# Four tiles for x between the parts, a tile for every layernorm, a new order of the parts, and the last pair's back half by sequences

### Which function is being tuned?

```python
x = x + 0.5 * ffn(layernorm(x))        # "ffn1"
x = x + block(layernorm(x))            # "attn", "gelu"
x = x + 0.5 * ffn(layernorm(x))        # "ffn2"

def ffn(x):      # w_gate, w_up (384, 128), w_down (128, 384): int32 times 1/127
    return (silu(x @ wg.T) * (x @ wu.T)) @ wd.T

def block(x):    # 16 heads of 8, rotary Q and K
    h = layernorm(x) * norm1_w + norm1_b
    x = x + attention(h) @ wo.T * ls1  # token t sees s when 0 <= t - s < 125
    h2 = layernorm(x) * norm2_w + norm2_b
    f = gelu(h2 @ w1.T + b1) @ w2.T + b2
    return x + f * ls2
```

### What does the change do?

x1 (after ffn1) and x2 (after the block) have four tiles each in place of two, so that their writers wait for pair i - 4 and not i - 2. The normalised input xn and its transposed halves hT are separate for each of the four layernorms. The integer weights are loaded into a tile that the attention uses only later. All lists of all engines are reordered, with 51 warm matmuls in place of 96, and the banks are given out anew. For pair 15, wo, u2, the gelu part, ffn2 and the store are cut in two: an entry with "sequence 0" or "sequence 1" works on two of the four tiles, and the semaphores count both.

```diff
+DEEP = 4
...
-    (0, "warm", 14), (0, "lnT", "ffn1"), (0, "warm", 4), (0, "gate", "ffn1", 0), (0, "gate", "ffn1", 1),
-    (0, "up", "ffn1", 0), (0, "gate", "ffn1", 2),
-    (0, "up", "ffn1", 1), (0, "up", "ffn1", 2), (0, "warm", 2), (0, "down", "ffn1"), (0, "warm", 20),
-    (0, "lnT", "attn"), (0, "warm", 10), (0, "qk", 0), (1, "lnT", "ffn1"),
...
+    (0, "warm", 14), (0, "lnT", "ffn1"), (0, "warm", 4), (0, "gate", "ffn1", 0), (0, "up", "ffn1", 0),
+    (0, "gate", "ffn1", 1), (0, "up", "ffn1", 1),
+    (0, "gate", "ffn1", 2), (0, "up", "ffn1", 2), (0, "warm", 5), (1, "lnT", "ffn1"), (0, "down", "ffn1"),
+    (1, "gate", "ffn1", 0),
+    (1, "up", "ffn1", 0), (1, "gate", "ffn1", 1), (0, "warm", 14), (0, "lnT", "attn"), (1, "up", "ffn1", 1),
+    (0, "warm", 3), (1, "gate", "ffn1", 2),
+    (0, "qk", 0), (1, "up", "ffn1", 2), (0, "qk", 1), (1, "down", "ffn1"), (2, "lnT", "ffn1"), (0, "v"), (0, "max", 0, 0),
+    (2, "gate", "ffn1", 0), (2, "up", "ffn1", 0), (0, "warm", 3), (0, "max", 0, 1), (2, "gate", "ffn1", 1), (1, "lnT", "attn"),
+    (0, "max", 1, 0), (0, "nmT", 0), (2, "gate", "ffn1", 2), (2, "up", "ffn1", 1), (0, "max", 1, 1), (1, "qk", 0),
...
+    (5, "w2"), (1, "gate", "ffn1", 2), (2, "qk", 0), (1, "up", "ffn1", 2), (3, "main", 0, 0), (4, "pv", 1), (2, "qk", 1),
+    (3, "max", 1, 1), (1, "down", "ffn1"), (5, "lnT", "ffn2"), (3, "main", 0, 1), (4, "wo"), (3, "nmT", 1),
+    (5, "gate", "ffn2", 0), (0, "lnT", "ffn1"), (3, "main", 1, 0), (5, "up", "ffn2", 0), (5, "gate", "ffn2", 1),
+    (5, "gate", "ffn2", 2), (5, "up", "ffn2", 1), (3, "main", 1, 1), (5, "up", "ffn2", 2), (2, "v"), (0, "gate", "ffn1", 0),
+    (4, "lnT", "gelu"), (2, "max", 0, 0), (5, "down", "ffn2"), (0, "up", "ffn1", 0), (0, "gate", "ffn1", 1),
+    (0, "up", "ffn1", 1), (2, "max", 0, 1), (3, "pv", 0), (4, "w1", 0), (4, "w1", 1), (4, "w1", 2), (1, "lnT", "attn"),
+    (4, "w1", 3), (2, "max", 1, 0), (2, "nmT", 0),
...
-    (2, "w1", 3), (2, "w2"), (1, "pv", 1), (1, "warm", 8), (1, "wo"), (2, "lnT", "ffn2"),
-    (2, "gate", "ffn2", 0), (2, "gate", "ffn2", 1),
-    (2, "up", "ffn2", 0), (2, "gate", "ffn2", 2), (2, "up", "ffn2", 1), (2, "up", "ffn2", 2), (1, "lnT", "gelu"),
-    (2, "down", "ffn2"), (1, "w1", 0), (1, "w1", 1), (1, "w1", 2), (1, "w1", 3), (1, "w2"), (1, "warm", 20), (1, "lnT", "ffn2"),
-    (1, "warm", 4), (1, "gate", "ffn2", 0), (1, "gate", "ffn2", 1), (1, "up", "ffn2", 0),
-    (1, "gate", "ffn2", 2), (1, "up", "ffn2", 1),
-    (1, "up", "ffn2", 2), (1, "down", "ffn2"),
...
+    (2, "w1", 3), (1, "wo", "sequence 0"), (2, "w2"), (1, "pv", 1), (1, "warm", 8), (1, "wo", "sequence 1"), (2, "lnT", "ffn2"),
+    (2, "gate", "ffn2", 0), (2, "up", "ffn2", 0), (2, "gate", "ffn2", 1), (2, "gate", "ffn2", 2), (2, "up", "ffn2", 1),
+    (2, "up", "ffn2", 2), (1, "lnT", "gelu", "sequence 0"), (1, "lnT", "gelu", "sequence 1"), (2, "down", "ffn2"),
+    (1, "w1", 0, "sequence 0"), (1, "w1", 1, "sequence 0"), (1, "w1", 2, "sequence 0"), (1, "w1", 3, "sequence 0"),
+    (1, "w1", 0, "sequence 1"), (1, "w1", 1, "sequence 1"), (1, "w1", 2, "sequence 1"), (1, "w2", "sequence 0"),
+    (1, "w1", 3, "sequence 1"), (1, "w2", "sequence 1"), (1, "lnT", "ffn2", "sequence 0"),
+    (1, "gate", "ffn2", 0, "sequence 0"), (1, "gate", "ffn2", 1, "sequence 0"), (1, "lnT", "ffn2", "sequence 1"),
+    (1, "gate", "ffn2", 2, "sequence 0"), (1, "up", "ffn2", 0, "sequence 0"), (1, "up", "ffn2", 1, "sequence 0"),
+    (1, "up", "ffn2", 2, "sequence 0"), (1, "gate", "ffn2", 0, "sequence 1"), (1, "up", "ffn2", 0, "sequence 1"),
+    (1, "gate", "ffn2", 1, "sequence 1"), (1, "gate", "ffn2", 2, "sequence 1"), (1, "up", "ffn2", 1, "sequence 1"),
+    (1, "up", "ffn2", 2, "sequence 1"), (1, "down", "ffn2", "sequence 0"), (1, "down", "ffn2", "sequence 1"),
...
+HALVES = ("sequence 0", "sequence 1")
+
+
+def without_half(which):
+
+    if which and which[-1] in HALVES:
+        return tuple(which[:-1]), HALVES.index(which[-1])
+    return tuple(which), None
...
-        return max(pair * self.per + (self.per if n is None else n), 0)
+    def of(self, pair, n=None, half=None):
+        return max((pair + (half or 0)) * self.per + (self.per if n is None else n), 0)
...
-        x1 = two("x1", [P, NT, D])
+        x1 = [sb(f"x1_{n}", [P, NT, D]) for n in range(DEEP)]
         u = two("u", [P, NT, D])
         x1b = two("x1b", [P, NT, D])
-        x2 = two("x2", [P, NT, D])
+        x2 = [sb(f"x2_{n}", [P, NT, D]) for n in range(DEEP)]
...
-        xn = two("xn", [P, NT, D])
+        xn = {b: sb(f"xn_{b}", [P, NT, D]) for b in LN}
         full = {b: sb(f"full_{b}", [P, TOK]) for b in ("attn", "gelu")}
-        hT = {b: two(f"hT_{b}", [P, TOK], F32R) for b in ("ffn1", "attn", "back")}
-        for b in ("gelu", "ffn2"):
-            hT[b] = hT["back"]
+        hT = {b: two(f"hT_{b}", [P, TOK], F32R) for b in LN}
...
+        gate_i, up_i, down_i = (pT[1][:, n, 0:HID].bitcast(I32) for n in range(3))
...
-                part(pair, pair % 2, name, *which)
+                which, half = without_half(which)
+                part(pair, pair % 2, name, *which, **({} if half is None else {"h": half}))
+
+        def tiles(h):
+
+            return slice(0, NT) if h is None else slice(NT // 2 * h, NT // 2 * (h + 1))
+
+        def span(h):
+            return slice(0, TOK) if h is None else slice(T * h, T * (h + 1))
+
+        def each(h):
+            return range(NT)[tiles(h)]
...
-                    if w == "ffn1":
-                        sc.wait_ge(xt_done["attn"].sem, xt_done["attn"].of(i - 1))
-                    elif w == "gelu":
-                        sc.wait_ge(xt_done["ffn2"].sem, xt_done["ffn2"].of(i - 1))
-                    sc.wait_ge(rs_done[w].sem, rs_done[w].of(i))
-                    for t in range(NT):
-                        ins = sc.activation(xn[SIDE[w]][:, t], src[:, t], ACT.Identity, bias=shift[w][par][:, t:t + 1],
+                    sc.wait_ge(xt_done[w].sem, xt_done[w].of(i - 1))
+                    sc.wait_ge(rs_done[w].sem, rs_done[w].of(i, None, h))
+                    for t in each(h):
+                        ins = sc.activation(xn[w][:, t], src[:, t], ACT.Identity, bias=shift[w][par][:, t:t + 1],
                                             scale=by[:, t:t + 1])
...
-                    three_products(bd[BANK[name, w]][:], [z[:, w * P:(w + 1) * P] for z in w12], [z[:] for z in hT["gelu"]])\
+                    pe.wait_ge(lo_done["gelu"].sem, lo_done["gelu"].of(i, None, h))
+                    three_products(bd[BANK[name, w]][:, span(h)], [z[:, w * P:(w + 1) * P] for z in w12], [z[:, span(h)] for z in hT["gelu"]])\
...
-                        ve.wait_ge(u_done.sem, u_done.of(i - 2))
+                        ve.wait_ge(rs_u_done.sem, rs_u_done.of(i - 2))
...
-                        ve.wait_ge(u_done.sem, u_done.of(i - 2))
-                        ve.wait_ge(xb_done.sem, xb_done.of(i - 2))
+                        ve.wait_ge(u_done.sem, u_done.of(i - DEEP))
+                        ve.wait_ge(xb_done.sem, xb_done.of(i - DEEP))
+                        ve.wait_ge(xn_done["attn"].sem, xn_done["attn"].of(i - DEEP))
                         ve.wait_ge(down_done[w].sem, down_done[w].of(i))
-                        ve.tensor_tensor(x1[par][:], x_in[par][:], y, ALU.add).then_inc(x1_done.sem, 1)
+                        ve.tensor_tensor(x1[i % DEEP][:], x_in[par][:], y, ALU.add).then_inc(x1_done.sem, 1)
...
-                    ve.wait_ge(out_stored.sem, out_stored.of(i - 2))
-                    ve.wait_ge(ux_done.sem, ux_done.of(i))
-                    ve.wait_ge(w2_done.sem, w2_done.of(i))
-                    ve.tensor_tensor(x2[par][:], x1b[par][:], bd[BANK["w2",]][:].rearrange("p (t d) -> p t d", t=NT), ALU.add)\
+                    ve.wait_ge(out_stored.sem, out_stored.of(i - DEEP))
+                    ve.wait_ge(ux_done.sem, ux_done.of(i, None, h))
+                    ve.wait_ge(w2_done.sem, w2_done.of(i, None, h))
+                    ve.tensor_tensor(x2[i % DEEP][:, tiles(h)], x1b[par][:, tiles(h)], bd[BANK["w2",]][:].rearrange("p (t d) -> p t d", t=NT)[:, tiles(h)], ALU.add)\
```

More of the change, by code:

```diff
@@ L84 @@
[L84 to L88, removed]
@@ new lines @@
+    (0, "qk", 0), (1, "up", "ffn1", 2), (0, "qk", 1), (1, "down", "ffn1"), (2, "lnT", "ffn1"), (0, "v"), (0, "max", 0, 0),
+    (2, "gate", "ffn1", 0), (2, "up", "ffn1", 0), (0, "warm", 3), (0, "max", 0, 1), (2, "gate", "ffn1", 1), (1, "lnT", "attn"),
[6 rows of a table added]
+    (1, "nmT", 1), (1, "main", 1, 0), (2, "v"), (4, "lnT", "ffn1"), (1, "main", 1, 1), (4, "gate", "ffn1", 0),
+    (4, "up", "ffn1", 0), (2, "max", 0, 0), (4, "up", "ffn1", 1), (4, "gate", "ffn1", 1), (2, "max", 0, 1),
+    (0, "lnT", "gelu"), (1, "pv", 0), (0, "w1", 0), (0, "w1", 1), (0, "w1", 2), (3, "lnT", "attn"), (0, "w1", 3),
@@ L118 @@
[L118 to L122, removed]
[11 rows of a table removed]
[4 rows of a table added]
@@ new lines @@
```

(152 more changed lines are left out.)

159 lines of the change are left out of this document (62 added, 97 removed), and 138 rows, old and new, of tables (BANK, PE_FIRST, PE_LAST, PE_ORDER).

### Where does the old version spend its time?

One profiled execution on the slowest core, in us unless ns is written; L12 is line 12 of the kernel. 1 busy time (PEld: TensorE's weight loads), 2 busy tenths in 40 slices (PEclk: granted clock), 3 DMA queues, 4 the chain that ended last, 5 costly groups with the idle time before them and its releaser, 6 DMA issues.

```text
span 773.8 us, 26942 instructions
## 1 busy us (share of the span) xinstructions
PE 725.0 (94%) x10944; PEld 583.4 (75%) x10944; DVE 540.4 (70%) x1282; ACT 548.1 (71%) x975; POOL 573.1 (74%) x858
## 2 busy tenths in 40 slices
PE   7789898999999999999999999999999999889885
PEld 3467687787888787787888878788878878677663
DVE  5676866777688677777778777777867667565433
ACT  2467687878786886877787786878688587777432
POOL 3569798979687777969777787969778796886510
PEclk9999999999999999999999999999999999999999
DMA  4000100010100101010100101010010101000000
GB/s 149 15 16 29 17 19 13 2 39 7 33 13 15 31 15 29 3 36 8 31 15 16 30 2 39 6 34 11 16 30 2 29 3 25 7 21 11 15 15 15
DMA packets 55612, 16.69 MB, mean 22 GB/s; under 512 B 37696, under 2 KB 54976, under 8 KB 55488
## 3 DMA queue, kind: packets, MB, share of 16 engines
q1 hardware_dynamic: 55488, 14.95, 8.3%
HBM read 6.54 MB, written 4.19 MB: 14 GB/s over the span
## 4 chain that ended last, share of the span: by engine, by line
PE 79%; ACT 9%; DVE 9%; issue 2%; POOL 1%; DMA 0%; DVEq 0%; ACTq 0%; POOLq 0%
PE D L767 12%; PE D L683 9%; PE bx L795 8%; PE bx L823 8%; PE D L864 8%; PE bo L835 7%; PE D L685 6%; PE D L684 6%; PE D L751 4%; PE bx L719 3%; DVE nm L979 3%; ACT L675 2%; PE bx L818 2%; ACT act L675 2%; PE D L849 2%
## 5 line engine op out<-in xcount | busy, mean ns | idle before, releaser
L979 DVE TENSOR_REDUCE nm<-bx 128x8 f32<-128x512 f32 (+4 forms) x160 | 146.2, 964 | 60.3 <-PE bx L725 50.4
L565 POOL TENSOR_TENSOR psum<-psum,pT 128x368 f32<-128x368 f32 (+1 forms) x192 | 162.5, 846 | 7.5
L658 ACT ACTIVATE pT<-bx 128x1872 f32<-128x1872 f32 x64 | 111.8, 1747 | 18.9 <-PE bx L725 11.6
L767 PE MATMUL D<-wdown,act 128*128 128x128 f32 x768 | 92.8, 278 | 3.0 <-DVE act L938 2.9
L767 PEld LDWEIGHTS D<-wdown,act 128*128 128x128 f32 x768 | 89.0, 192 | 8.0 <-DVE th L931 2.9
L931 DVE SCALAR_TENSOR_TENSOR th<-th,D 128x512 f32<-128x512 f32 x96 | 64.8, 684 | 40.1 <-ACT th L641 39.8
L567 POOL TENSOR_TENSOR psum<-pT 128x128 f32<-128x128 f32 (+2 forms) x160 | 88.6, 571 | 0.0
L641 ACT ACTIVATE th<-D 128x512 f32<-128x512 f32 x96 | 55.8, 592 | 36.1 <-PE D L685 31.2
L938 DVE TENSOR_TENSOR act<-th,D 128x512 f32<-128x512 f32 x96 | 64.6, 683 | 23.7 <-PE D L685 23.2
L795 PE MATMUL bx<-kT,qblk 32*128 32x156 f32 (+3 forms) x2048 | 77.0, 287 | 1.4 <-DVE nm L979 1.4
L795 PEld LDWEIGHTS bx<-kT,qblk 32*128 32x128 f32 x2048 | 68.3, 186 | 9.1 <-issue 5.9
(11 more groups left out here) (146 smaller groups left out, 1673.3 us busy)
## 6 DMA issues: line engine op xcount, KB each, us to landing
x_in<-in_x SPq DMA_DIRECT2D x16, 256.0 KB, 2.9
vblk<-vn SPq DMA_DIRECT2D x256, 16.0 KB, 1.9
out_y<-x SPq DMA_DIRECT2D x16, 256.0 KB, 2.3
w<-in_w SPq DMA_DIRECT2D x2, 256.0 KB, 5.7
bconst<-in_bconst SPq DMA_DIRECT2D x1, 414.0 KB, 4.7
fconst<-in_fconst SPq DMA_DIRECT2D x1, 276.0 KB, 4.5
gate_i<-in_w_gate SPq DMA_DIRECT2D x1, 192.0 KB, 3.0
up_i<-in_w_up SPq DMA_DIRECT2D x1, 192.0 KB, 2.9
```

The source lines that it names most:

```text
L565: pool.tensor_tensor(to, to, p[0], ALU.add).then_inc(acc_done.sem, 1)
L658: sc.activation(pT[w][:, :, at:at + wide], bxv[:, :, 0:wide], ACT.Exp, scale=HD ** -0.5).then_inc(exp_done.sem, 1)
L767: mm = pe.matmul(to[:, t * D:(t + 1) * D], act[SIDE[w]][:, n, t * P:(t + 1) * P], wdown[:, n], start=(n == 0), stop=(n == CH - 1))
L979: ins = ve.tensor_reduce(nm[w][:, run[0]:run[-1] + 1].rearrange("p b g -> p g b"), bxv[:, :, at:at + wide * len(run)].rearrange("p g (b c) ...
```

### How long did it take before?

| | |
|---|---|
| time, median of 3 (us) | 776.76 (776.49 to 776.9) |
| the profiled execution (us) | 775.59, span 773.8 |
| granted TensorE clock, mean | 0.995 |
| TensorE matmul busy | 725.0 us, 94% |
| GpSimd / ScalarE / VectorE busy | 573.1 (74%) / 548.1 (71%) / 540.4 (70%) us |
| TensorE busy from 600 to 650 us | 48.63 of 50 us |
| TensorE busy from 650 to 700 us | 45.05 of 50 us |
| TensorE busy from 720 to 740 us | 15.25 of 20 us |
| TensorE busy from 740 us to the end | 24.13 us |

### What happened to the run time?

Faster: a run takes 0.63% less time than it did.

The changed kernel takes 771.27 us (median of four, 770.92 to 773.01) where the kernel before took 776.83; the ratio is 0.9937, 95% interval 0.9924 to 0.9951. It is faster, as forecast, but by 5.6 us and not by 12.8; the time lies at the upper end of the forecast's range (756 to 772), and the gain is less than half of the one forecast.

A forecast was written before the change was run, and what follows sets the result against it. TensorE was taken to set the time, so gains lie mainly at the two ends: 776.8 less 5 (start), 1 (middle) and 6.5 (end) gives about 764 us, range 756 to 772.

The forecast's parts named there:

- The start: First 100 us, TensorE idle 17.2 us: pair 1's gate and up products replace pair 0's waits behind fillers, winning 5 us.
- The rivals: Set in follow-ups: new tiles alone give most of 7 us (771 or less); 21 fewer start fillers alone give 772 to 774.
- The middle: Steady stretch: TensorE is busy 98.23 of 100 us, so a new order wins only 1 us.
- The other side that the forecast named: Steady stretch: new waits cost 3 to 4 us in each 100, making about 781 us; chance of slower 0.07.
- The end: Last pair, alone and cut into two sequences: 6.5 us won in all.
- sequence 1's half of w2 would run beside sequence 0's layernorm: Last pair: half of w2, 1.9 us, runs beside the first half's statistics.
- The term for the layernorm between w2 and gate: Last pair, from w2 to first gate product: 1.9 us of overlap plus 3.2 us from halved wide operations, 5.1 us won.
- The fixed cost of twice as many instructions: Last pair cut in two: each instruction's fixed cost is paid twice as often, losing about half a microsecond.
- gate and up fill each other's waits: Last pair's ffn2: the halves' gate and up products fill each other's waits; with half a residual and store, 2 us won.
- the shorter end: Last pair's finish: only half a residual and half a store end it; counted with gate and up overlap, 2 us won.

### Why was the prediction right about the start and wrong about the end?

**The outcome and its main cause.** The kernel fell from 776.83 to 771.27 us, ratio 0.9937. The gain comes from the new order of the parts, mostly at the start of the kernel; in the traces the lead is 7.4 us when pair 14 is complete (737.71 against 745.12 us), and the cut of pair 15 into two sequences gives 2.7 us of it back. Two causes were shown by mending them: TensorE's clock fell to half for 14 us where fillers had been taken out, and a shared bank made each half wait for the other. Together they are worth 4.6 us; what is left is that cutting the stages costs more than was forecast. With only pair 15 made whole again, fillers included, the kernel took 768.92 us (ratio to the kernel before 0.9906). The forecast was 764 us, 12.8 us less than before, from 5 at the start, 1 in the middle and 6.5 at the end. (It calls the last pair pair 7; it is pair 15.)

**The start: forecast 5 us, and it held within an us.** The step said that products of pair 1 would take the place of fillers and idle time while pair 0's serial chain runs. In the steady stretch the changed kernel writes each x2 (the sum after the gelu part) about 5.2 us earlier. About 1.1 us of that is probably a low clock at 84 to 87 us in the trace of the kernel before: with the new tiles alone, in the old order and at full clock there, the same work took 7.59 us and not 8.72. The two also differ in their tiles, so that it is the clock is argued and not shown. Against that trace the lead is about 4.2 us. Five traces of the new order show no low clock there, and two of three of the old one do; whether the order keeps it away or chance did is open. A second count, a rough one, points the same way: over the first 200 us TensorE is busy 178.35 us before and 179.81 after, and with 21 fillers fewer at about 0.22 us (20 of them took 4.48 us) that is some 6 us more of real work. The rivals fell: four x tiles and separate layernorm tiles under the old order took 774.46 us (ratio 0.999, interval with 1 in it), and the old kernel with the same 43 fillers at the start 776.66 us (1.0014). That it is the order is thus left by exclusion and by the traces; the order of the start wasn't run by itself, as its lags tie it to the rest. Nor was the new order run with the old tiles, so that it needs the new ones, as the forecast says, isn't shown.

**The middle: forecast 1 us, measured nothing.** The pace is 44.02 us a pair before and 44.08 after, and TensorE is busy 98.23 and 97.78 of the 100 us from 200 on. More tiles took away waits that TensorE wasn't waiting on. The other side that the forecast named, 3 to 4 us lost in each 100 of this stretch and 781 us in all, didn't come either. The further 2.2 us of lead (5.2 to 7.4) come in the drain, after 500 us, where the new order places what is left differently; which entries of it do so was not separated. No step of the forecast counted them, so it is luck that they make up for a part of what the end lost, and without them the time would have been above the range, by an estimate 773.5 us (771.27 and 2.2).

**The end: forecast 6.5 us faster, measured 2.7 us slower.** This is the step that failed. The forecast was that sequence 1's half of w2 would run beside sequence 0's layernorm and that gate and up of the halves would fill each other's waits. From the end of pair 14's down products on, in us (chain of each profile; the last row is the span's end). "Whole pair 15" is the changed kernel with the last pair uncut and its 24 fillers back; "fillers" is the changed kernel with 20 fillers between the halves; "banks" has both halves of w2, and their transposes ahead of ffn2, in other banks, those of pv and of the score passes; "both" has the fillers and the banks:

| until | before | changed | whole pair 15 | fillers | banks | both |
|---|---|---|---|---|---|---|
| pair 15's w2 done | 7.5 | 11.2 | 7.8 | 10.0 | 8.3 | 9.2 |
| first gate product | 7.8 | 2.4 | 7.9 | 2.4 | 2.9 | 2.4 |
| first down product | 7.1 | 11.4 | 6.1 | 9.6 | 11.0 | 8.7 |
| last down product done | 2.9 | 3.7 | 2.9 | 3.7 | 3.7 | 3.7 |
| end of the span | 3.4 | 2.7 | 3.4 | 2.7 | 2.7 | 2.7 |
| sum | 28.7 | 31.4 | 28.3 | 28.5 | 28.7 | 26.8 |

- The term for the layernorm between w2 and gate had the right size: the forecast took 5.1 us off it, and 7.8 us became 2.4, 5.4 us off. But it stands between two stages that the forecast held fixed or thought would shrink, and both grew, by 3.7 and 4.3 us.
- The clock was left out. The change takes the 24 fillers out of this stretch, which the diff shows, and the forecast didn't ask what they were for. Between the halves TensorE was busy 0.94 of 2 us, then the granted clock fell from 1.00 to 0.50 for about 14 us, half-width matmuls stepped at 0.21 us in place of 0.12, and w2's second half took 3.19 us in place of 2.07. (Idleness of one such stretch isn't enough: the same trace has 0.51 of 2 us from 726 to 728 us, and 1.00 there.) With 20 fillers put between the halves the clock stayed at 1.00 from 740 to 760 us and the stretch fell from 31.4 to 28.5 us. It isn't one chance trace: the mean clock of the whole run was 0.987 to 0.991 in the eight runs of the cut kernel without fillers there (four of them with other banks), and 0.991 to 0.998, seven of eight at 0.996 or more, in those with them. The Trainium skill, "TensorE: Matmul & The Clock Gate", section "What's actually happening", says that the array's clock is gated by how busy it has recently been, with full and half rate as the two states; by that rule the trace agrees, with 1.00 and 0.50.
- The banks tied the halves together. The last w1 product of sequence 1 waited 0.98 us for x2 of sequence 0, and the transposes of sequence 0 0.61 us for x2 of sequence 1, since w1, w2 and the transposes share a bank and the program frees a bank as a whole; with other banks the stretch took 28.7 us and not 31.4, and w2 was done 8.3 us after pair 14's down and not 11.2, part of which is that the clock then fell only after w2.
- The fixed cost of twice as many instructions was mis-sized at half a microsecond, and "gate and up fill each other's waits", forecast with the shorter end at 2 us, failed. VectorE takes 0.42 us for 256 columns where 512 take 0.69, and ScalarE's gelu 0.48 in place of 0.61 to 0.69. With clock and banks both mended, w1, gelu and w2 of the cut pair still take 9.2 us against 7.8 of the whole one, and gate to down 8.7 against 6.1, since sequence 1's transposes come 3.3 us after sequence 0's (753.30 against 750.00) and both halves must pass; the down products take 3.7 against 2.9. So 4.8 of the 5.5 us won at the layernorm go back in these three stages. The mended kernel took 768.28 us (ratio 0.9898), hardly less than the whole pair's 768.92 (0.9906).
- So of the 9.2 us between the forecast for the end and its measure, clock and banks together account for 4.6 (31.4 less 26.8), and the other 4.6 are what cutting these stages costs beyond what was counted: mended, the cut pair takes 1.9 us less than before. Even of that about 1 us needs no halves: uncut, with gate and up in the new order and on the new banks, the stage from gate to down fell from 7.1 to 6.1 us.
